# Constant products in the prologue, a feed-forward output computed in the other orientation, one more expert split ahead, and moved positions

**Profiler page.** The page is one execution under the profiler, slowest core; times in us unless marked ns, Lnnn a source line. Parts: engine busy times, 40 slices in busy tenths (PEclk is TensorE's granted clock), DMA queues, the critical chain, the costliest instruction groups (busy, mean ns, idle before and its releaser), DMA issues.

```text
span 461.4 us, 6106 instructions
## 1 busy us (share of the span) xinstructions
PE 420.7 (91%) x1926; PEld 316.5 (69%) x1926; DVE 309.0 (67%) x637; ACT 284.6 (62%) x490; POOL 181.9 (39%) x198
## 2 busy tenths in 40 slices
PE   5972799999988999999899999999899999999995
PEld 2641566766656767777577767777577888888885
DVE  2889458678997556577886655677886654554553
ACT  5386565768678446477687537477687555555541
POOL 8211333336443532434653532533653145345320
PEclk9987589999989989999999989999999999999996
DMA  8441031011000000000000000000000000000000
GB/s 243 126 137 48 23 91 58 35 50 42 1 1 0 25 0 0 2 23 2 0 0 2 24 0 1 1 23 2 1 1 1 0 1 1 1 0 1 1 23 25
DMA packets 14768, 11.73 MB, mean 25 GB/s; under 512 B 1424, under 2 KB 11920, under 8 KB 14736
## 3 DMA queue, kind: packets, MB, share of 16 engines
q1 hardware_dynamic: 14496, 11.32, 8.2%
q10 hardware_dynamic: 240, 0.02, 0.0%
HBM read 10.28 MB, written 1.05 MB: 25 GB/s over the span
## 4 chain that ended last, share of the span: by engine, by line
PE 53%; ACT 12%; DVE 9%; issue 6%; POOL 2%; ACTq 0%; DVEq 0%
PE down_ps L1142 6%; PE down_ps L1144 6%; PE down_ps L1143 6%; PE gate_ps L1142 6%; PE up_ps L1142 5%; PE up_ps L1144 5%; PE up_ps L1143 5%; PE gate_ps L1143 5%; PE gate_ps L1144 5%; DVE silu L937 5%; ACT silu L630 4%; ACT h_hi L624 3%; ACT hid L605 1%; POOL h_lo L531 1%; DVE lnx L848 1%
## 5 line engine op out<-in xcount | busy, mean ns | idle before, releaser
L531 POOL TENSOR_TENSOR h_lo<-silu,h_hi 128x512 fp32r<-128x512 f32 x102 | 135.2, 1326 | 185.7 <-ACT h_hi L624 185.6
L937 DVE TENSOR_TENSOR silu<-silu,up_ps 128x512 f32<-128x512 f32 x156 | 106.7, 684 | 92.5 <-PE up_ps L1144 63.6
L624 ACT ACTIVATE h_hi<-silu 128x512 fp32r<-128x512 f32 x156 | 98.4, 630 | 113.5 <-DVE silu L937 113.4
L630 ACT ACTIVATE silu<-gate_ps 128x512 f32<-128x512 f32 x156 | 91.6, 587 | 28.4 <-PE gate_ps L1144 20.6
L1142 PE MATMUL up_ps<-xT_hi,wx_hi 128*128 128x512 f32 x144 | 59.9, 416 | 5.4 <-DVE silu L937 5.1
L1142 PE MATMUL gate_ps<-xT_hi,wx_hi 128*128 128x512 f32 x140 | 62.8, 449 | 1.9 <-ACT silu L630 1.9
L1144 PE MATMUL up_ps<-xT_hi,wx_lo 128*128 128x512 f32 x144 | 58.0, 403 | 0.0
L1143 PE MATMUL up_ps<-xT_lo,wx_hi 128*128 128x512 f32 x144 | 58.0, 403 | 0.0
L1142 PE MATMUL down_ps<-h_hi,wx_hi 128*128 128x512 f32 x144 | 57.5, 399 | 0.0
L1143 PE MATMUL down_ps<-h_lo,wx_hi 128*128 128x512 f32 x144 | 56.9, 395 | 0.0
L1144 PE MATMUL down_ps<-h_hi,wx_lo 128*128 128x512 f32 x144 | 56.9, 395 | 0.0
(11 more groups left out here) (200 smaller groups left out, 628.5 us busy)
## 6 DMA issues: line engine op xcount, KB each, us to landing
stage<-in_L_cond_Wg SPq DMA_DIRECT2D x8, 256.0 KB, 2.9
stage<-in_L_cond_Wu SPq DMA_DIRECT2D x8, 256.0 KB, 2.6
stage<-in_L_cond_Wd SPq DMA_DIRECT2D x8, 256.0 KB, 2.9
xin<-in_x SPq DMA_DIRECT2D x4, 256.0 KB, 2.8
out<-x_all SPq DMA_DIRECT2D x4, 256.0 KB, 2.2
x_all<-in_L_ffn_w SPq DMA_DIRECT2D x2, 256.0 KB, 3.5
b_bc<-in_L_ffn_b SPq DMA_DIRECT2D x1, 256.0 KB, 4.8
g_bc<-in_L_ffn_ln_g SPq DMA_DIRECT2D x1, 256.0 KB, 4.5
```

The costliest lines, as they stand in the source:

```text
L531: pool.tensor_tensor(h_lo[:, g % RING, :], prod[:, g % 3, :], h_hi[:, g % RING, :].bitcast(F32), ALU.subtract).then_inc(lo_pool_ok, 1)
L624: act.activation(h_hi[:, g % RING, :], prod[:, g % 3, :], ACT.Copy).then_inc(hi_ok, 1)
L630: act.activation(silu[:, g % 3, :], gate_ps[:, g % 2, :], ACT.Silu).then_inc(silu_ok, 1)
L937: dve.tensor_tensor(prod[:, g % 3, :], silu[:, g % 3, :], up_ps[:, g % 2, :], ALU.mult)\
```

**Starting point.**

| what | value |
|---|---|
| median of 3 runs | 460.6 us (458.19 to 460.86) |
| the profiled execution, its time | 463.38 us |
| its span | 461.4 us |
| TensorE (PE) busy | 420.7 us (91%) |
| VectorE (DVE) busy | 309.0 us (67%) |
| ScalarE (ACT) busy | 284.6 us (62%) |
| GpSimd (POOL) busy | 181.9 us (39%) |
| mean granted TensorE clock | 0.955 |

**Reference program.**

```python
x = x + L0_ffn(L0_cond(x, W1, b1, v, itok))      # masked attention pooling, then a quantised two-layer block
x = x + L1_ffn(L1_cond(x, fside, sgate, Wg, Wu, Wd, Sg, Su, Sd), w_gate, w_up, w_down)

def L1_cond(h, g, sg, ...):        # h is (8, 256, 128); 8 experts and a shared one, D 128, F 512
    expert_outs = einsum('ebsf,efd->ebsd', silu(h @ Wg) * (h @ Wu), Wd)
    expert_output = einsum('be,ebsd->bsd', g, expert_outs)
    shared = (silu(h @ Sg) * (h @ Su)) @ Sd
    return (1 - sg) * expert_output + sg * shared

def L1_ffn(x, w_gate, w_up, w_down):   # hidden 384, integer weights over 127
    return (silu(x @ wg.T) * (x @ wu.T)) @ wd.T
```

**Patch.** The feed-forward output is accumulated with the weights as the stationary operand (three products of 512 columns for a chunk instead of twelve of 128), which leaves it transposed; ScalarE copies it to `fT`, TensorE turns it back with four transposes, and VectorE adds it to the tile. Products of a constant (`idle`) are put between the prologue's steps on TensorE. The fourth expert is split in the prologue, its low part by TensorE and ScalarE. The bias addition on GpSimd moves from position 24 to 32, the last slots of `layer0` move, `LAG` goes from 6 to 5, and `LOW_DVE` has 10 entries instead of 13.

```diff
 QMAX = 127.0
 ROUND = 12582912.0
-XB_SLOT = 24
+XB_SLOT = 32
 Q1_SLOT = (14, 15)
 EXP_SLOT = 8
 GELU_SLOT = 22
+TURN_BACK_SLOT = 22
+ADD_SLOT = 23
 CENTRE_SLOT = (23, 24, 26, 28)
 NORM_SLOT = (24, 26, 28, 30)
-MAX_SLOT = (25, 27, 29, 31)
-ROUND_SLOT = (26, 28, 30, 32)
-TURN_SLOT = (28, 30, 32, 34)
-TAKE_SLOT = (29, 31, 33, 35)
-FFN0_SLOT = (30, 32, 34, 36)
+MAX_SLOT = (25, 27, 29, 30)
+ROUND_SLOT = (26, 28, 30, 31)
+TURN_SLOT = (28, 31, 32, 34)
+TAKE_SLOT = (29, 31, 32, 34)
+FFN0_SLOT = (31, 32, 34, 35)
 END = 39
...
 FFN_AT = (5, 7, 8)
-LOW_DVE = (0, 1, 2, 6, 8, 14, 15, 21, 22, 31, 32, 34, 37)
-LAG = 6
+LOW_DVE = (0, 2, 3, 6, 14, 15, 21, 25, 30, 35)
+LAG = 5
 LAST_LAG = 3
 RING = 6
-EXPERTS_BEFORE = 3
-HIGH_PRE = {3: (0, 1, 2, 3, 4, 5), 8: (6,), 22: (7, 8)}
-LOW_PE = {3: (0,), 9: (1, 2, 3, 4, 5, 6), 20: (7, 8)}
-LOW_TAKE = {7: (0,), 9: (1, 2, 3, 4), 21: (5, 6), 23: (7, 8)}
-SPLIT_FIRST = {0: (3, 0), 1: (3, 1), 2: (3, 2), 3: (4, 0), 4: (4, 1), 5: (4, 2), 7: (5, 0), 9: (5, 1), 11: (5, 2),
-               13: (6, 0), 15: (6, 1), 17: (6, 2), 19: (7, 0), 20: (7, 1), 21: (7, 2), 24: (8, 0), 26: (8, 1),
-               28: (8, 2)}
+EXPERTS_BEFORE = 4
+HIGH_PRE = {3: (0, 1, 2, 3, 4, 5), 8: (6,), 22: (7, 8), 24: (9, 10, 11)}
+LOW_PE = {3: (0,), 9: (1, 2, 3, 4, 5, 6), 20: (7, 8), 28: (9,), 30: (10,), 32: (11,)}
+LOW_TAKE = {7: (0,), 9: (1, 2, 3, 4), 21: (5, 6), 23: (7, 8), 29: (9,), 31: (10,), 33: (11,)}
+IDLE_FIRST = 5
+IDLE_AFTER = {0: 2, 2: 2, 3: 5, 7: 4, 9: 3, 17: 2, 18: 2, 19: 2}
+IDLE_IN_BANK_OF = {20: (14, 6), 28: (4, 8), 30: (1, 8), 34: (1, 10), 36: (2, 10), 38: (4, 10)}
+SPLIT_FIRST = {3: (4, 0), 4: (4, 1), 7: (4, 2), 9: (5, 0), 12: (5, 1), 13: (5, 2), 15: (6, 0), 16: (6, 1), 17: (6, 2),
+               18: (7, 0), 19: (7, 1), 20: (7, 2), 23: (8, 0), 26: (8, 1), 28: (8, 2)}
 def at_least(eng, sem, value):
...
 
-    TAKEN = {k: n + 1 for n, k in enumerate(sorted(LAST_OF, key=LAST_OF.get))}
-
-    def bank_free(k):
+    TAKEN = {k: n + 1 for n, k in enumerate(sorted((q for q in LAST_OF if q[1] != "ffn"), key=LAST_OF.get))}
+
+    def last_user(k):
 
         earlier = [q for q in FIRST_OF if BANK[q] == BANK[k] and FIRST_OF[q] < FIRST_OF[k]]
-        return TAKEN[max(earlier, key=FIRST_OF.get)] if earlier else 0
+        return max(earlier, key=FIRST_OF.get) if earlier else None
 
...
+        def ffn_out(t):
+
+            return fT[:, :] if t < NT - 1 else acc[:, :]
 
         ffn1_ps = (up_ps[:, 1, 0:H1], down_ps[:, 0, 0:H1], down_ps[:, 1, 0:H1])
 
...
             def store_tile(t):
-                sp.wait_ge(read_ok, TAKEN[t, "ffn"])
+                sp.wait_ge(out_ok, t + 1)
                 rows = slice(t * NBLK, (t + 1) * NBLK)
...
+            def ffn_take(t):
+                act.wait_ge(down_ok, LAST_OF[t, "ffn"] + 1)
+                if t < NT - 1:
+                    at_least(act, fps_ok, t)
+                else:
+                    act.wait_ge(ylo_ok, NT)
+                act.activation(ffn_out(t), down_ps[:, BANK[t, "ffn"], :], ACT.Copy).then_inc(fT_ok, 1)
+
             def tile(t, ahead):
                 for pos in range(len(SEQ[t])):
                     g = BASE[t] + pos
...
                         mixture_high(t - 1)
+                    if 0 < t < NT - 1 and DUE[g - 2] < LAST_OF[t - 1, "ffn"] <= DUE[g - 1]:
+                        ffn_take(t - 1)
                     if ahead is not None and pos != GELU_SLOT:
...
                 tile(t, t + 1 if t + 1 < NT else None)
             mixture_high(NT - 1)
+            ffn_take(NT - 2)
             for g in range(BASE[NT], CHUNKS):
                 gate_silu(g)
                 high(g)
+            ffn_take(NT - 1)
 
 
         @block.vector
...
 
             def output(t):
 
-                dve.wait_ge(down_ok, LAST_OF[t, "ffn"] + 1)
+                dve.wait_ge(fps_ok, t + 1)
                 dve.wait_ge(x1kept, t + 1)
                 rows = x1_all[:, t * NBLK:(t + 1) * NBLK, :]
-                dve.tensor_tensor(rows, down_ps[:, BANK[t, "ffn"], :].rearrange("p (j d) -> p j d", j=NBLK), rows,
-                                  ALU.add).then_inc(read_ok, 1)
+                bank = bank_a if t == NT - 1 else bank_b
+                dve.tensor_tensor(rows, bank[:, :].rearrange("p (j d) -> p j d", j=NBLK), rows, ALU.add)\
+                    .then_inc(out_ok, 1)
 
...
                         low(g - 1)
+                    if 0 < t < NT - 1 and pos == ADD_SLOT:
+                        output(t - 1)
...
             mixture_low(NT - 1)
-            output(NT - 2)
             for g in range(BASE[NT], CHUNKS):
                 multiply(g)
                 if by_dve(g):
                     low(g)
+            output(NT - 2)
...
                         if j == 0:
                             pe.wait_ge(z_ok, NBLK * t + NBLK)
+                            at_least(pe, out_ok, t - 1)
                         if j >= 1:
...
                 pe.wait_ge(*low_done(g))
-                if g == FIRST_OF[k]:
-                    at_least(pe, read_ok, bank_free(k))
+                user = last_user(k)
+                if g == FIRST_OF[k] and user is not None:
+                    if user[1] == "ffn":
+                        pe.wait_ge(fT_ok, user[0] + 1)
+                    else:
+                        pe.wait_ge(read_ok, TAKEN[user])
                 if kind == "expert":
                     e, f = c // FC, c % FC
                     if f == 0 and t == 0:
                         expert_split(pe, e)
                     a = 2 * F + f * P
-                    ins = three(down_ps[:, BANK[k], :], wx_hi[:, e, a:a + P], wx_lo[:, e, a:a + P], h_hi[:, n, :],
-                                h_lo[:, n, :], f == 0, f == FC - 1)
+                    w = wx_hi[:, e, a:a + P], wx_lo[:, e, a:a + P]
+                    first, last = f == 0, f == FC - 1
                 else:
-                    for j in range(NBLK):
-                        ins = three(down_ps[:, BANK[k], j * D:(j + 1) * D], h_hi[:, n, j * P:(j + 1) * P],
-                                    h_lo[:, n, j * P:(j + 1) * P], wf_hi[:, 2, c * P:(c + 1) * P],
-                                    wf_lo[:, 2, c * P:(c + 1) * P], c == 0 and j == 0, c == GC - 1, shared=True)
-                ins.then_inc(down_ok, 1)
+                    w = wf_hi[:, 2, c * P:(c + 1) * P], wf_lo[:, 2, c * P:(c + 1) * P]
+                    first, last = c == 0, c == GC - 1
+                three(down_ps[:, BANK[k], :], *w, h_hi[:, n, :], h_lo[:, n, :], first, last).then_inc(down_ok, 1)
+
+            def turn_back(t):
+                pe.wait_ge(fT_ok, t + 1)
+                if t < NT - 2:
+                    pe.wait_ge(z_ok, NBLK * (t + 2) + NBLK - 1)
+                bank = bank_a if t == NT - 1 else bank_b
+                for j in range(NBLK):
+                    ins = pe.transpose(bank[:, j * P:(j + 1) * P], ffn_out(t)[:, j * P:(j + 1) * P], ident[:, :])
+                ins.then_inc(fps_ok, 1)
 
             def downs(first, last):
                 for g in range(first, last + 1):
                     if ahead is not None:
                         for slot in slots_at(t, pos):
                             layer0(slot, ahead)
-
+                    if 0 < t < NT - 1 and pos == TURN_BACK_SLOT:
+                        turn_back(t - 1)
+
+            def idle(n, bank):
+                for _ in range(n):
+                    pe.matmul(bank[:, 0:P], ones[:, :], ones[:, :], start=True, stop=True)
+
+            pe.wait_ge(const_ok, 5)
+            idle(IDLE_FIRST, up_ps[:, 1, :])
             pe.wait_ge(const_ok, 9)
             for slot in range(END):
                 if slot == 2:
...
                     transpose_ffn1()
                 for n in LOW_PE.get(slot, ()):
                     split_low(n)
+                idle(IDLE_AFTER.get(slot, 0), up_ps[:, 1, :])
+                if slot in IDLE_IN_BANK_OF:
+                    count, n = IDLE_IN_BANK_OF[slot]
+                    pe.wait_ge(wlo_ok, n + 1)
+                    idle(count, low_bank(n))
             pe.wait_ge(wflo_ok, 1)
             pe.wait_ge(wlo_ok, 3 * EXPERTS_BEFORE)
             for t in range(NT):
             downs(DUE[-1] + 1, BASE[NT] - 1)
             for g in range(BASE[NT], CHUNKS):
                 gate_up(g)
+            turn_back(NT - 2)
             downs(BASE[NT], CHUNKS - 1)
+            turn_back(NT - 1)
 
 
 _INS = ["x", "itok_B_0_2", "fside_Bx8_0", "condB_sharedgateprob", "L0_cond_W1", "L0_cond_b1", "L0_cond_v",
```

More of the change, by code:

```diff
@@ L252, in build @@
         neg_f32 = acc[0:LO + NB, 0:NB * P].rearrange("p (b q) -> p b q", b=NB)
+        fT = sb("fT", [P, TT])
         y_hi = sb("y_hi", [P, TT], F32R)
@@ L346, in build @@
         ylo_ok = sem("ylo_ok")
+        fT_ok = sem("fT_ok")
+        fps_ok = sem("fps_ok")
+        out_ok = sem("out_ok")
         stored = sem("stored")
@@ L972, in take @@
                     if first < LAST_OF[k] <= last:
-                        (output(k[0]) if k[1] == "ffn" else mix(*k))
+                        mix(*k)
```

(4 more changed lines are left out.)

**After the run.** Run time went down by 3.4%.

The changed kernel takes 444.7 us as a median (442.7 to 445.8), the kernel before 460.7 us (458.2 to 461.0): a ratio of 0.9664, with a 95% interval of 0.9631 to 0.9697. The gain is 15.5 us by the ratio, where 10.7 us was forecast.

A forecast was written before the change was run, and what follows sets the result against it. TensorE was taken to bound the kernel, busy 420.7 of 461.4 us. The terms summed as 460.6 - 5.5 - 2.5 - 3 + 2 - 1.5 = 450.1 us; predicted 450.0 us, range 443.5 to 456.5.

The forecast's parts named there:

- The moved slots, the lag and the bias addition: Middle tiles: slots, lag and bias addition shrink the remaining waits a little, 1.5 us less.
- The lag: Middle tiles: named together with slots and bias addition in one term of 1.5 us less, without its own size.
- The feed-forward output: Feed-forward chunks on TensorE: 3 products instead of 12, 7.6 us less over 12 chunks; net of turns 5.5 us less.
- The four turns back: Feed-forward output on TensorE: 16 added transposes, estimated at 0.1 to 0.2 us each, so 2 us more.
- The clock of the ramp: First chunks, 44 to 58.4 us, at 0.51 of TensorE's clock: constant products should keep it up, 2.5 us less.
- The fourth expert: Its splits leave tile 0, 3 us less there; copies, splits and TensorE products in the prologue cost 2 us more.
- The way to a slower kernel: Prologue stretched by 5 us or more, position-22 turn back stalling TensorE 2 us per tile, clock falling: about 466 us; slower 0.05.

**Why the prediction was right, and where its sum was wrong.**

The prediction had the direction (faster, 450.0 us) and the range; the measured 444.7 us lies 1.2 us inside its lower end. That is in part luck: the range was wide enough for a term that was seven to eight times too small. The main cause of the gain is one that the prediction had as its smallest term: where the work between the engines stands. The moved positions together are worth 11 to 12 us: with all of them put back the kernel took 455.3 us, 12.3 us more than the changed kernel by the ratios to the kernel before and 10.6 by the times, at the same mean granted clock (0.985 and 0.986). The two that matter are the lag between a chunk and its down product (five instead of six) and the bias addition on GpSimd (position 32 instead of 24): changed alone in the kernel before, these two numbers take it to 0.9824 of its time, 8.1 us of the 15.5 us, again at nearly the same clock (0.968 against 0.965). What each of the two gives by itself is less sure, 4.5 and 3.7 us with an uncertainty of 3 to 4 us each.

- **The moved slots, the lag and the bias addition, forecast as 1.5 us: mis-sized by a factor of seven to eight.** The step that failed was to let "the middle tiles' remaining waits shrink a little": no row stood behind the 1.5 us, and tile 0, where TensorE was not busy for 8.6 us against 3.6 and 3.7 in the middle tiles, was left out of this term. The runs showed 10.6 to 12.3 us in its place: with all positions put back, tiles 0, 1 and 2 were 2.7, 4.6 and 2.9 us longer. Part of it was hard to find as a wait. A wait of VectorE for GpSimd does not show as a wait: it shows as a longer VectorE instruction. The kernel before had it in plain sight in tile 0, on the timeline of VectorE and GpSimd:

```profile
124.11 0.74 DVE L887 SCALAR_TENSOR_TENSOR hid<-hid,mv,g_bc 128x512 f32<-128x512 f32 x1
124.13 1.78 POOL L512 TENSOR_TENSOR xin<-xin,b_bc 128x512 f32<-128x512 f32 x1
...
124.78 1.68 DVE L895 SCALAR_TENSOR_TENSOR hid<-hid,a,be_bc 128x512 f32<-128x512 f32 x1
...
125.86 1.71 POOL L531 TENSOR_TENSOR h_lo<-silu,h_hi 128x512 fp32r<-128x512 f32 x1
126.38 1.75 DVE L931 TENSOR_TENSOR wx_lo<-stage,wx_hi 128x512 fp32r<-128x512 f32 x1
128.04 0.67 DVE L937 TENSOR_TENSOR silu<-silu,up_ps 128x512 f32<-128x512 f32 x1
...
128.77 0.50 PE L1142 MATMUL up_ps<-xT_hi,wx_hi 128*128 128x512 f32 x1 [2.42 <-DVE silu L937]
```

  The passes take turns: the addition starts beside a VectorE pass and takes 1.78 us instead of 1.2, VectorE's next pass, 0.75 us elsewhere, takes 1.68, the low part 1.71 instead of 1.29, a weight split 1.75 instead of 0.69. The multiplication that TensorE needs comes last, and TensorE idles 2.42 us; in the stretch from 127.8 to 132.8 us its mean granted clock is 0.71, which adds to the cost. In tiles 1 and 2 the same pass takes 1.68 us too, without the weight split behind it, and TensorE idles 0.74 and 0.75 us. The Trainium skill, "SBUF — State Buffer", section "SBUF: two separate sides", says that VectorE passes with two SBUF inputs and GpSimd instructions that read SBUF share a port pair as an exclusive lock: the one that starts first has it for the whole instruction, and the other waits. The trace agrees, but for some 0.2 us of overlap (beside the addition the delayed pass ended 0.55 us behind it, where it takes 0.74 by itself): 1.68 to 1.76 us instead of about 0.75 where the VectorE pass starts second, 1.71 to 1.78 instead of 1.2 to 1.3 where the GpSimd one does, and 0.67 to 0.69 as always for the multiplication with one input in PSUM. With the bias addition put back at position 24 alone the kernel took 447.8 us, 3.7 us more, and TensorE waited 1.8 us for the delayed multiplication in tile 1.
- **The lag.** With the lag of six put back alone the kernel took 449.1 us, 4.5 us more. Behind the exponentials several down products are issued in one run; with a lag of six the run holds one more, and a feed-forward product in it waits 0.60 us for VectorE's weighted sum of the experts to empty its bank, so that the next gate product, and with it silu, comes 1.5 us late in a tile. TensorE is not busy for 3.4 us of tile 2 then, instead of 1.4; the rest of the 2 us are waits whose cause was not followed. The prediction named the lag and gave it no price of its own.
- **The feed-forward output, forecast as 5.5 us: right within the uncertainty.** With the old orientation put back the kernel took 447.5 us, 4.7 us more by the ratio and 2.9 by the times. Three products of 512 columns start 0.23 us apart where twelve of 128 started 0.11 apart, and that showed in every stage that has such chunks: tiles 1 and 2 were 1.2 and 1.4 us longer with the old orientation, the last stage 2.7. The four turns back, put at 2 us by an estimate of 0.1 to 0.2 us a transpose, took 0.60 to 0.66 us each, so 0.15 to 0.17 a transpose.
- **The clock of the ramp, forecast as 2.5 us: not shown.** The granted clock of the prologue did rise from 0.86 to 1.00 and the first 10 us of chunks no longer ran at the lower level of 1.2 GHz, though the clock then fell to 0.66 for 5 us. But the prologue became only 1.2 us shorter, and without the constant products the median was 443.6 us, 1.0 us more by the ratios, 1.1 less by the times, and within the uncertainty. In one execution without them the clock of the prologue fell, and prologue and tile 0 took 4.4 us longer; two others, at a mean clock of 0.991 and 0.992, were faster than any of the changed kernel. So what the products are worth hangs on whether the clock falls without them, and how often it does stays open.
- **The fourth expert, forecast as 3 us less in tile 0 and 2 us more in the prologue: not shown.** With three experts ahead the kernel took 444.5 us, 1.6 us more by the ratio, with an uncertainty of almost 3. Tile 0 was 1.1 us longer with three, and the prologue, which should have been 2 us shorter, was 1.0 us longer.
- **The way to a slower kernel** that the prediction named, a stretched prologue and a turn back that stalls TensorE, did not come: the prologue, whose ScalarE chain was called full but was busy 31.6 of 52.8 us, became shorter with six more ScalarE passes in it, and a turn back takes 0.60 us in the middle tiles, with no wait of TensorE for it.

The parts put back one at a time cost 4.7, 1.0, 1.6 and 12.3 us, 19.6 us together, where the change gains 15.5: the sum differs from the gain by less than its uncertainty, since each part carries 2 to 4 us, and the times alone give 12.2 us for the parts and 16.1 for the change. Whether the parts add up is thus not shown. The late slots (2.0 us) and the low parts moved from VectorE to GpSimd (1.4 us) stay open within that; so does what the constant products are worth.

**What to carry to other kernels.**

Compare the mean length of one instruction form on VectorE between the places where it runs: where the same pass takes 1.7 us instead of 0.75, look at what GpSimd does at that moment, and move one of the two before counting instructions. When an engine issues in order, look at what stands ahead of the product that the next engine waits for: a lag shorter by one chunk made the run of held-back products ahead of silu shorter. Undoing one number in the new kernel, and changing the two that matter in the old one, priced them in a way that a guess at the waits did not.

**What the runs showed of the hardware.**

A 128x512 addition on GpSimd and a VectorE pass with both inputs in SBUF hardly overlap: 0.74 us became 1.72 us, ending 0.55 us behind the addition, and the next VectorE pass, which started behind the next GpSimd one, took 1.76. Where the GpSimd pass started second, it took 1.73 instead of 1.29. The records count it as busy time (70.88 us instead of 68.93 in a tile). A VectorE multiplication with one input in PSUM kept its 0.67 to 0.69 us beside GpSimd. A float32r product of 128 columns started every 0.11 us, half of the 0.23 us of one with four times the columns.
